# A depthwise-conv and projection kernel: last ring sum and stores in quarters, with one quarter on ScalarE and GpSimd and ring taps shared out anew

**Trace summary.** How to read it: one execution, slowest core, us unless ns; L and a number is a source line. 1 busy time by engine, 2 the same in 40 slices (tenths; PEclk the granted TensorE clock), 3 DMA queues, 4 the chain that set the end, 5 groups by cost and what they waited for, 6 DMA issues and landing times.

```text
span 134.3 us, 1653 instructions
## 1 busy us (share of the span) xinstructions
PE 125.8 (94%) x513; PEld 96.5 (72%) x513; DVE 125.4 (93%) x231; ACT 109.5 (82%) x117; POOL 115.3 (86%) x88
## 2 busy tenths in 40 slices
PE   5999999999999999999999999999999599999860
PEld 5976888888886887688877887688867288768520
DVE  6579899999899999999999999999999999999970
ACT  2589989999999999999999999999999998051000
POOL 6261999999899999999999999999999999999800
PEclk9999999999999999999999999999999999999999
DMA  3999999990080044498797927994789649989546
GB/s 82 273 263 198 198 197 201 200 181 5 2 161 0 0 89 77 41 115 155 163 117 104 195 62 78 99 192 106 78 78 182 135 44 112 110 125 198 119 97 137
DMA packets 35848, 16.68 MB, mean 124 GB/s; under 512 B 34048, under 2 KB 34176, under 8 KB 35456
## 3 DMA queue, kind: packets, MB, share of 16 engines
q0 software_dynamic: 1488, 6.93, 38.6%
q1 hardware_dynamic: 32720, 9.18, 37.0%
q10 hardware_dynamic: 1632, 0.48, 1.7%
HBM read 5.46 MB, written 4.19 MB: 72 GB/s over the span
## 4 chain that ended last, share of the span: by engine, by line
POOL 39%; ACT 20%; DVE 19%; issue 13%; PE 6%; DVEq 1%; POOLq 0%; ACTq 0%
POOL RING_SUM L333 37%; DVE ACC L622 14%; ACT G L430 6%; ACT PROD L468 6%; PE YP L660 3%; DVE ACC L618 3%; ACT HI L420 2%; ACT weff L410 2%; ACT HI L439 2%; ACT LO L441 2%; ACT RING_SUM L459 2%; PE YP L756 1%; DVE F L633 1%; POOL LO L320 1%; DVEq L100 1%
## 5 line engine op out<-in xcount | busy, mean ns | idle before, releaser
L333 POOL TENSOR_TENSOR RING_SUM<-RING_SUM,PROD 128x900 f32<-128x900 f32 (+1 forms) x44 | 90.8, 2075 | 3.3
L622 DVE SCALAR_TENSOR_TENSOR ACC<-G,coef,ACC 128x480 f32<-128x480 f32 (+3 forms) x134 | 83.4, 703 | 0.0
L468 ACT ACTIVATE PROD<-G,coef 128x900 f32<-128x900 f32 (+1 forms) x44 | 43.5, 1049 | 0.0
L696 PE MATMUL YP<-HI,wlo 128*128 128x512 f32 (+1 forms) x146 | 38.1, 413 | 0.0
L696 PE MATMUL YP<-LO,whi 128*128 128x512 f32 (+1 forms) x146 | 36.5, 401 | 0.0
L696 PE MATMUL YP<-HI,whi 128*128 128x512 f32 (+1 forms) x146 | 35.9, 398 | 0.4 <-ACT HI L420 0.4
L696 PEld LDWEIGHTS YP<-HI,wlo 128*128 128x128 f32 x146 | 27.5, 189 | 8.7 <-issue 2.9
L696 PEld LDWEIGHTS YP<-HI,whi 128*128 128x128 f32 x146 | 27.3, 189 | 7.5 <-ACT HI L420 0.8
L696 PEld LDWEIGHTS YP<-LO,whi 128*128 128x128 f32 x146 | 27.5, 189 | 7.1 <-issue 1.0
L430 ACT ACTIVATE G<-X,nbias,rstd 64x1024 f32<-64x1024 f32 x16 | 21.1, 1320 | 0.8 <-DVE nbias L540 0.5
L451 ACT ACTIVATE Y<-YP 64x1024 f32<-64x1024 f32 x14 | 15.3, 1094 | 5.8 <-PE YP L756 5.5
(11 more groups left out here) (66 smaller groups left out, 58.5 us busy)
## 6 DMA issues: line engine op xcount, KB each, us to landing
X<-in_x_dram SPq DMA_DIRECT2D x16, 256.0 KB, 5.9
LO<-G POOLq DMA_DIRECT2D x7, 527.5 KB, 5.3
X<-Y POOLq DMA_DIRECT2D x6, 512.0 KB, 7.3
out_dram<-X SPq DMA_DIRECT2D x12, 256.0 KB, 4.4
out_dram<-X SPq DMA_DIRECT2D x6, 128.0 KB, 2.3
XS<-in_x_dram SPq DMA_DIRECT2D x2, 256.0 KB, 4.0
XS<-in_x_dram SPq DMA_DIRECT2D x1, 512.0 KB, 6.7
out_dram<-X ACTq DMA_DIRECT2D x2, 128.0 KB, 2.6
```

The costliest lines, as they stand in the source:

```text
L333: pool.tensor_tensor(dst, dst, prod(b, k), ALU.add).then_inc(prod_added, 1)
L468: act.activation(prod(b, k), g_tap(b, POOL_OF[b][k + 1]), ACT.Copy, scale=of5(POOL_OF[b][k + 1])).then_inc(prod_ready, 1)
L622: dve.scalar_tensor_tensor(half_part(ACC, tap, h), half_tap(b, tap, h), of5(tap), half_part(ACC, tap, h), ALU.mult, ALU.add).then_inc(acc_ ...
L696: mm = nc.tensor.matmul(dst, w[:, n, :], src, start=start, stop=False, skip_group_check=True)
```

**Starting point.**

| what | value |
|---|---|
| median of 3 runs | 136.77 us |
| the profiled execution's own time | 136.06 us |
| its span in the trace | 134.3 us |
| TensorE matmul busy | 125.8 us (94%), 513 matmuls |
| VectorE busy | 125.4 us (93%) |
| GpSimd busy | 115.3 us (86%) |
| ScalarE busy | 109.5 us (82%) |
| GpSimd ring addition (L333), mean of one | 2,075 ns, 44 of them |
| ScalarE copy of y (L451), 64 x 1024, mean of one | 1,094 ns |
| last stores, 128 KB, issue to landing on ScalarE's queue | 2.6 us |

**Computes.**

```python
def _L0_conv_ref(x, w1, w3, w5, w_proj):          # x: (8, 32, 64, 64) float32
    xd = jnp.concatenate([x[:, :, 0::2, 0::2], x[:, :, 0::2, 1::2], x[:, :, 1::2, 0::2], x[:, :, 1::2, 1::2]], axis=1)
    feats = jnp.concatenate([_dwconv(xd, w1, 1), _dwconv(xd, w3, 3), _dwconv(xd, w5, 5)], axis=1)   # depthwise
    y = jnp.einsum('bchw,oc->bohw', feats, w_proj[:, :, 0, 0])      # 1x1 projection, 384 -> 128
    ll, lh, hl, hh = jnp.split(y, 4, axis=1)                        # the four go back to the 2x2 places
    out = jnp.zeros((y.shape[0], c, y.shape[2] * 2, y.shape[3] * 2), y.dtype)
    out = out.at[:, :, 0::2, 0::2].set(ll).at[:, :, 0::2, 1::2].set(lh).at[:, :, 1::2, 0::2].set(hl).at[:, :, 1::2, 1::2].set(hh)
    return out

def reference(x, w1, w3, w5, w_proj):
    return x + _L0_conv_ref(_gn(x), w1, w3, w5, w_proj)   # _gn: group norm, one channel in a group
```

**Patch.** Image 7's ring sum is joined, projected and added in quarters of 8 rows. TensorE no longer holds back the last three low taps of bank 1 until the first half of F is projected. The first quarter is copied out of PSUM by ScalarE and gets x from GpSimd; VectorE adds x for the other three, and each quarter has its own two stores. GpSimd adds 6 ring taps of image 0 where it added 5, so that VectorE has one fewer there. TensorE's one ring tap goes from image 6 to image 3, so that VectorE has one fewer in image 3 and one more in image 6.

```diff
@@ -33,11 +33,11 @@
 INNER = [(0, -1), (0, 1)] + [(dy, dx) for dy in (-1, 1) for dx in (-1, 0, 1)] + [(0, 0)]
 RING = [(dy, dx) for dy in range(-2, 3) for dx in range(-2, 3) if max(abs(dy), abs(dx)) == 2]
 POOL_TAPS = [(2, 0), (-2, -2), (-2, 2), (2, -2), (2, 2), (-2, -1), (2, 1), (-1, -2), (1, 2)]
-POOL_N = [5, 6, 6, 6, 7, 7, 7, 8]
+POOL_N = [6, 6, 6, 6, 7, 7, 7, 8]
 POOL_OF = [POOL_TAPS[:n] for n in POOL_N]
 DVE_FIRST = (-2, 0)
 EXTRA = (2, -1)
-EXTRA_IMAGES = (6,)
+EXTRA_IMAGES = (3,)
 DVE_OF = [[DVE_FIRST] + [t for t in RING if t not in POOL_OF[b] + [DVE_FIRST] + [EXTRA] * (b in EXTRA_IMAGES)]
           for b in range(B)]
 PE_TAPS = INNER + [EXTRA]
@@ -57,7 +57,8 @@
 COLS = 2 + PAIRS - 1
 SUMS = 3
 SLOTS = 4
-HELD = 3
+QUARTER = PH // 4
+LAST_ROWS = [(QUARTER, BANK_ROWS), (BANK_ROWS, BANK_ROWS + QUARTER), (BANK_ROWS + QUARTER, PH)]
 AREAS = 3
 ADD_X_AT = {(b + AREAS, 0): b for b in range(B - AREAS)}
 ADD_X_AT[(7, 1)] = 5
@@ -177,7 +178,7 @@
         first_prod, prod_ready, prod_added = sem("first_prod"), sem("prod_ready"), sem("prod_added")
         acc_half = [sem(f"acc_half{h}") for h in range(2)]
         f_ready = sem("f_ready")
-        last_bank = sem("last_bank")
+        last_quarter, quarter_copied, quarter_added = sem("last_quarter"), sem("quarter_copied"), sem("quarter_added")
         inner_done, conv_done, y_copied = sem("inner_done"), sem("conv_done"), sem("y_copied")
         half_added, last_added, stored = sem("half_added"), sem("last_added"), sem("stored")
         row_added = [sem(f"row_added{b}") for b in range(B - 2)]
@@ -267,10 +268,13 @@
             for half in range(2):
                 sp.wait_ge(half_added, half + 1)
                 store(B - 2, half * BANK_ROWS, (half + 1) * BANK_ROWS)
-            for half in range(2):
-                sp.wait_ge(last_added, 2 * half + 2)
-                store_rows(sp, B - 1, 0, half * BANK_ROWS, (half + 1) * BANK_ROWS)
-            sp.wait_ge(stored, 16 * (2 * B + 4))
+            for n, (r0, r1) in enumerate(LAST_ROWS):
+                if n == len(LAST_ROWS) - 1:
+                    sp.wait_ge(quarter_added, 1)
+                    store_rows(sp, B - 1, 0, 0, QUARTER)
+                sp.wait_ge(last_added, 2 * n + 2)
+                store_rows(sp, B - 1, 0, r0, r1)
+            sp.wait_ge(stored, 16 * (2 * (B - 1) + 2 + 8))
 
         @block.gpsimd
         def _(pool):
@@ -379,6 +383,10 @@
                 xr = X[0:HALF, PAIRS - 1, rows, :].rearrange("p h w -> p (h w)")
                 yr = Y[0:HALF, (PAIRS - 1) % 2, rows, :, :].rearrange("p h w j -> p (h w j)")
                 pool.tensor_tensor(xr, xr, yr, ALU.add).then_inc(half_added, 1)
+            pool.wait_ge(quarter_copied, 2)
+            xr = X[HALF:P, PAIRS - 1, 0:QUARTER, :].rearrange("p h w -> p (h w)")
+            yr = Y[HALF:P, (PAIRS - 1) % 2, 0:QUARTER, :, :].rearrange("p h w j -> p (h w j)")
+            pool.tensor_tensor(xr, xr, yr, ALU.add).then_inc(quarter_added, 1)
 
         @block.scalar
         def _(act):
@@ -493,9 +501,20 @@
                     act.activation(weff[:, N_INNER, :], wpT[:, 2, :], ACT.Copy, scale=of5(EXTRA)).then_inc(extra_scaled, 1)
                     act.activation(whi[:, N_INNER, :], wpT[:, 2, :], ACT.Copy, scale=of5(EXTRA)).then_inc(extra_scaled, 1)
             copy_y(B - 2)
-            for half in range(2):
-                act.wait_ge(last_added, 2 * half + 2)
-                store_rows(act, B - 1, 1, half * BANK_ROWS, (half + 1) * BANK_ROWS)
+            act.wait_ge(last_quarter, 2)
+            act.wait_ge(row_added[B - 5], 16)
+            for j in range(2):
+                if j == 1:
+                    act.wait_ge(last_added, 1)
+                act.activation(Y[HALF:P, (PAIRS - 1) % 2, 0:QUARTER, :, j],
+                               YP[HALF * j:HALF * (j + 1), (B - 1) % AREAS, 0:QUARTER * PW].rearrange("p (h w) -> p h w", w=PW),
+                               ACT.Copy).then_inc(quarter_copied, 1)
+            for n, (r0, r1) in enumerate(LAST_ROWS):
+                if n == len(LAST_ROWS) - 1:
+                    act.wait_ge(quarter_added, 1)
+                    store_rows(act, B - 1, 1, 0, QUARTER)
+                act.wait_ge(last_added, 2 * n + 2)
+                store_rows(act, B - 1, 1, r0, r1)
 
         @block.vector
         def _(dve):
@@ -627,9 +646,10 @@
                 if b >= 2:
                     dve.wait_ge(conv_done, b - 1)
                 dve.wait_ge(prod_added, products_before(b + 1))
-                for h in range(2):
-                    rows = slice(h * BANK_ROWS, (h + 1) * BANK_ROWS)
-                    dve.wait_ge(acc_half[h], steps_before(b + 1))
+                size = QUARTER if b == B - 1 else BANK_ROWS
+                for r0 in range(0, PH, size):
+                    rows = slice(r0, r0 + size)
+                    dve.wait_ge(acc_half[r0 // BANK_ROWS], steps_before(b + 1))
                     dve.tensor_tensor(F[:, b % 2, rows.start * PW:rows.stop * PW].rearrange("p (h w) -> p h w", w=PW),
                                       ACC[:, rows, :], RING_SUM[:, b % SUMS, rows, :], ALU.add).then_inc(f_ready, 1)
 
@@ -644,12 +664,13 @@
                         between[b, k]()
                 add_ring_sum(b)
 
-            for half in range(2):
-                dve.wait_ge(last_bank, half + 1)
-                r0 = half * BANK_ROWS
-                for j in range(2):
-                    xr = X[HALF:P, PAIRS - 1, r0:r0 + BANK_ROWS, :].rearrange("p h (w j) -> p h w j", j=2)[:, :, :, j]
-                    yr = YP[HALF * j:HALF * (j + 1), (B - 1) % AREAS, r0 * PW:(r0 + BANK_ROWS) * PW].rearrange("p (h w) -> p h w", w=PW)
+            for r0, r1 in LAST_ROWS:
+                dve.wait_ge(last_quarter, 2 if r1 <= BANK_ROWS else 4)
+                for j in (1, 0):
+                    if j == 0 and r1 == BANK_ROWS:
+                        dve.wait_ge(quarter_copied, 1)
+                    xr = X[HALF:P, PAIRS - 1, r0:r1, :].rearrange("p h (w j) -> p h w j", j=2)[:, :, :, j]
+                    yr = YP[HALF * j:HALF * (j + 1), (B - 1) % AREAS, r0 * PW:r1 * PW].rearrange("p (h w) -> p h w", w=PW)
                     dve.tensor_tensor(xr, yr, xr, ALU.add).then_inc(last_added, 1)
 
         @block.tensor
@@ -732,9 +753,8 @@
             def low(b):
 
                 pe.wait_ge(lo_ready[b], 16 if b > 0 else 1)
-                held = HELD if b == B - 1 else 0
                 for n in range(N_INNER):
-                    mm = tap_matmuls(b, n, whi, LO, banks=range(BANKS) if n < N_INNER - held else [0])
+                    mm = tap_matmuls(b, n, whi, LO)
                     if (b, n) in COMBINE_AT:
                         combine(*COMBINE_AT[b, n])
                 if b in EXTRA_IMAGES:
@@ -746,19 +766,21 @@
 
             def ring(b):
 
-                pe.wait_ge(f_ready, 2 * b + (2 if b < B - 1 else 1))
+                pe.wait_ge(f_ready, 2 * b + 2)
                 for bank in range(BANKS):
-                    if b == B - 1 and bank == 1:
-                        for n in range(N_INNER - HELD, N_INNER):
-                            tap_matmuls(b, n, whi, LO, banks=[1])
-                        pe.wait_ge(f_ready, 2 * B)
                     cols = slice(bank * 512, (bank + 1) * 512)
                     mm = nc.tensor.matmul(YP[:, b % AREAS, cols], wpT[:, 2, :], F[:, b % 2, cols],
                                           start=False, stop=True, skip_group_check=True)
-                    if b == B - 1:
-                        mm.then_inc(last_bank, 1)
-                if b < B - 1:
-                    mm.then_inc(conv_done, 1)
+                mm.then_inc(conv_done, 1)
+
+            def last_ring():
+
+                b = B - 1
+                for q in range(PH // QUARTER):
+                    pe.wait_ge(f_ready, 2 * b + q + 1)
+                    cols = slice(q * QUARTER * PW, (q + 1) * QUARTER * PW)
+                    nc.tensor.matmul(YP[:, b % AREAS, cols], wpT[:, 2, :], F[:, b % 2, cols],
+                                     start=False, stop=True, skip_group_check=True).then_inc(last_quarter, 1)
 
             for _ in range(WARM[1]):
                 keep_warm(ident[:, :], P)
@@ -778,7 +800,7 @@
             for b in range(B):
                 high(b)
                 low(b)
-            ring(B - 1)
+            last_ring()
 
 
 # ---- launch: one core ----
```

**Predicted.** TensorE and VectorE, both almost without a gap, were taken to bound the kernel; SyncE's last store near 130.4 us plus a 2.9 us tail gave a 133.3 us span, 1.0 us less. Predicted 135.7 us, between 134.8 and 136.8.

**Effect.** About level: a run takes 0.41% less time than it did.

The changed kernel took 135.78 us in the median (20 runs), beside 136.76 us for the kernel before (20 runs). The medians lie 0.98 us apart; the ratio, which compares fast runs alone, is 0.9959, with a 95% interval of 0.9943 to 0.9976. That is 0.56 us less (0.33 to 0.78 us), and clearly less than before.

What follows compares the result with a forecast made beforehand.

Steps and rivals of the forecast that it cites:

- TensorE's wait for image 5's sum goes: TensorE at image 5's ring matmuls: its 1.50 us wait should be gone, as F comes 2.5 us earlier.
- the last join starts 1.2 us earlier: VectorE in image 7: its last join starts near 125.1 us instead of 126.4.
- the quarter projections and additions: Image 7: TensorE's four ring quarters done near 127.9 us; VectorE's quarter additions, 0.35 us each, end near 129.5, not 131.2.
- GpSimd comes 1.5 us later: GpSimd's added 2.08 us tap: image 6's additions end near 128.5 us instead of 127.0, the quarter's near 129.8.
- SyncE's last store goes out near 130.4 us, at 0.4 us an issue, and the tail behind it takes 2.9 us: SyncE's stores after 128.5 us: last issue near 130.4 against 131.2 before, then a 2.9 us tail against 3.1.
- its strongest way to a slower time: End stores: GpSimd late by 2.1 us or more, stores queue in crowded DMA, 137.4 us; slower by over 2%: 0.03.

Runs made afterwards that it cites:

- the tap moves alone: Kernel before with only GpSimd's sixth tap in image 0 and TensorE's tap in image 3 instead of 6, last image in halves: ratio 0.9984 to the kernel before.
- the quarters alone: Full change without the two tap moves: taps as in the kernel before, last image in quarters: ratio 0.9975 to the kernel before.

**Why the prediction was right in its direction and too large in its gain.**

The time of 135.78 us was 0.08 us from the forecast and within its range, and within 2% of before, as forecast. The gain was forecast at 1.0 us of span and measured as 0.56 us (ratio 0.9959, interval 0.9943 to 0.9976). That the time came so near is in part luck: the medians of the two kernels happen to lie 0.98 us apart, more than the ratio gives.

**The main cause.** The change brings the last join of VectorE forward, and spends a good part of that again in the stores: the last addition comes 1.3 us earlier (129.9 against 131.2 us with starts aligned), the kernel gains 0.56 us. The tap that GpSimd does more in image 0 makes it end image 6 about 1.7 us later (128.7 against 127.0 us with starts aligned). Image 6's second half, 256 KB, can only be stored after that, and so goes out together with image 7's 512 KB (all but a first 64 KB of ScalarE's). The sixteen DMA engines are then full (busy share 1.01 and 1.08 at 201 and 227 GB/s in two whole microseconds near the end), and the last row can't land earlier. Before, the stores of image 6 were through by 129.3 us, and the engines then stood still for 1.2 us until VectorE's additions released image 7's; there VectorE set the end. With that tap left out of the result, and nothing else of VectorE's or TensorE's work changed, the kernel took 0.9891 of the time of before (0.9848 to 0.9933) instead of 0.9959, 0.9 us less. So GpSimd's lateness carries time. That it does so by the bytes rests on the traces: with that tap left out, and also with image 7 stored in two halves, 787 KB move in one stretch of about four microseconds that starts some 0.9 us after GpSimd's end, and the span ends behind it. With 240 KB of image 6's second half not stored and GpSimd as late as in the change, the kernel took 0.9934 (0.9913 to 0.9956), 0.34 us less than the change; that points the same way, but the interval overlaps the change's own, so the times alone do not show the bytes' share.

**Step: TensorE's wait for image 5's sum goes.** Right. The 1.50 us wait is not in the trace after. A new wait of 0.3 us stands before image 6's projections, where the forecast had none.

**Step: the last join starts 1.2 us earlier.** Right in kind, somewhat too large. In the full change's profiled execution it was 0.8 us with starts aligned, with the tap moves alone 1.1 us.

**Step: the quarter projections and additions.** Right for the projections, forecast to be done near 127.9 us and ended at 128.0 aligned. The additions were forecast to end near 129.5 us at 0.35 us each, and ended at 129.9: a quarter's addition took 0.42 us, more than half of a half's 0.69.

**Step: GpSimd comes 1.5 us later.** Right, 1.7 us. The quarter's addition ended at 130.05 us aligned, forecast 129.8.

**Step: SyncE's last store goes out near 130.4 us, at 0.4 us an issue, and the tail behind it takes 2.9 us.** This is the term that was mis-sized. SyncE's last issue started at 132.4, aligned 131.6 us, later than the 131.2 us of before, because its last three issues took 0.56 to 0.77 us each. The tail behind it was 2.5 us. The two make 134.1 us where 133.3 was forecast. The forecast counted issues and took a fixed time for landing; the bytes behind GpSimd's end should have been divided by the rate that the kernel before already showed (201 GB/s at a share of 0.91). As an estimate: 0.72 MB (256 KB of image 6 and 448 KB of image 7) take 3.6 us at 0.2 MB/us. In the trace of before, bytes first move 0.9 us after the issue at 129.7 us, and the span ends 0.9 us after the last byte moved. From the forecast 128.5 us for GpSimd's end this gives 133.9 us, and from the measured 128.7 us 134.1. The forecast did name this path, as its strongest way to a slower time (a late GpSimd and stores queued in a crowded DMA), but only for a GpSimd late by 2.1 us and more; at 1.7 us it already took back part of the gain.

**Not the number of issues.** SyncE's long issues look like the cause. But with image 7 stored in two halves on each engine, two issues fewer on SyncE, the kernel took 0.9986 (0.9959 to 1.0012), and with one of image 6's stores moved to ScalarE 1.0002 (0.9975 to 1.0028): no gain in either over the change's 0.9959 (0.9943 to 0.9976). With the stores in halves SyncE's issues took 0.52 us at most, with the engines as full and the end no sooner. Nor did SyncE wait for GpSimd's addition of the first quarter: that ended at 130.8 us, and SyncE reached its store at 131.7 us. The Trainium skill, DMA: Bandwidth & Descriptors, section Issuing engines are not separate DMA queues, says that transfers started by different engines run on the same 16 DMA engines, and that starting them on several saves only the time to issue. The run with the store moved to ScalarE agrees: its DMA share was 0.97 and 0.96 in the microseconds near the end.

**The rate.** Image 6's and 7's rows go out as 256-byte packets, a row of 64 floats each (all the packets of the last 14 us before are under 512 bytes), and the full engines move 178 to 227 KB in a microsecond. The same page of the Trainium skill, section Specifications, asks for transfers of at least 512 B to run at line rate. The trace shows these stores only in small packets; no run here stored longer ones, so what longer ones would gain is not shown.

**Still open.** The taps alone (0.9984, 0.9959 to 1.0008) and the quarters alone (0.9975, 0.9947 to 1.0003) each have an interval that reaches 1, so their single shares are not settled, only that neither gives the forecast 1.0 us. How much of the 0.9 us of the kernel with the tap left out goes by the bytes, and how much by the order of SyncE's list behind GpSimd, was not measured apart. Nor was it separated whether ScalarE's one product fewer adds to that gain; ScalarE waits 7.2 us before its last copies there, as in the full change.

**What to carry to other kernels.**

When an engine off the critical path gets more work, follow what it releases at the end: here a GpSimd tap in image 0 costs nothing for 120 us and then delays 256 KB of stores until they go out together with the last image's. Size a tail of stores by bytes over the rate that full DMA engines show, counted from the last moment at which the bulk of them may start, and add what passes until the first bytes move and after the last (0.9 us each here); compare that with the end by issues and additions, and take the later one. Compare profiled executions from an event inside the kernel, not from the start of the span: the start alone moved by 0.8 us here, more than the change.

**What the runs showed of the hardware.**

The time that SyncE takes to issue a store isn't fixed, and it does not simply follow how busy the DMA engines are. An issue after a pause took 0.32 us, also at a DMA share of 0.92 (stores in halves, at 130.6 us). An issue straight behind another took 0.49 us, also with the engines standing still, at a share of 0.01 (before, at 127.4 us):

```profile
L248 SPq DMA_DIRECT2D out_dram<-X x1: 489/489/489, 127.4 to 127.4; - x1
```

Longer ones were seen only with the DMA engines busy: 0.67 us with the taps moved alone (share 1.04), 0.56 to 0.77 us in the full change, and up to 1.03 us with one store moved to ScalarE:

```profile
L249 SPq DMA_DIRECT2D out_dram<-X x1: 1030/1030/1030, 129.1 to 129.1; - x1
```

But busy engines did not always bring them. With all bytes stored, in halves, SyncE's longest issue behind GpSimd's end was 0.52 us at shares of 0.76 to 0.92; with 240 KB fewer and as many issues as in the change it was 0.47 us. What makes an issue long is open; each of these is one execution. A long issue is a reason to look at the DMA engines, and does not by itself say that the issues set the end.

When the engines had stood still, a store's bytes began to move some 0.9 us after its issue started (before at 129.7 us, and with the stores in halves at 129.2 us).
